# Remaining routed tiles and the last chunk's dense experts interleaved, accumulators opened without zero products, expert offsets from a second table

**Trace summary.** How to read it: one execution, slowest core, us unless ns; L and a number is a source line. 1 busy time by engine, 2 the same in 40 slices (tenths; PEclk the granted TensorE clock), 3 DMA queues, 4 the chain that set the end, 5 groups by cost and what they waited for, 6 DMA issues and landing times.

```text
span 638.2 us, 18074 instructions
## 1 busy us (share of the span) xinstructions
PE 569.3 (89%) x6773; PEld 436.3 (68%) x6871; DVE 491.9 (77%) x1133; ACT 430.6 (67%) x745; POOL 202.5 (32%) x186
## 2 busy tenths in 40 slices
PE   2565899999999997999999999999999998888884
PEld 1354577777777775777777777777777786765553
DVE  6999577787697875768787878787878877676587
ACT  2576798677777764777777677777776775655573
POOL 4787000020020383001102774202027743505440
PEclk9879799999999998999999999999999998999998
DMA  9700666884454444454544655544445512223431
GB/s 255 281 1 2 198 193 208 286 251 140 161 206 163 150 173 175 150 166 150 166 162 146 210 192 179 182 150 167 162 146 204 195 40 80 79 68 92 112 85 51
DMA packets 64645, 98.60 MB, mean 154 GB/s; under 512 B 4120, under 2 KB 45872, under 8 KB 64560
## 3 DMA queue, kind: packets, MB, share of 16 engines
q1 hardware_dynamic: 58592, 87.83, 41.3%
q0 software_dynamic: 3584, 7.35, 3.9%
q10 hardware_dynamic: 2384, 2.26, 1.3%
HBM read 80.63 MB, written 16.78 MB: 153 GB/s over the span
## 4 chain that ended last, share of the span: by engine, by line
PE 67%; issue 10%; DVE 10%; DVEq 5%; ACT 4%; POOL 4%; DMA 1%; ACTq 0%
PE ps_s L746 9%; PE ps_o L802 8%; PE ps_o L806 8%; PE ps_o L804 8%; PE ps_s L741 7%; PE ps_s L744 7%; PE ps_s L745 4%; POOL xs_rows L533 3%; PE ps_y L852 2%; PE ps_y L847 2%; PE ps_z L835 2%; PE ps_y L853 1%; PE ps_t L817 1%; PE ps_y L854 1%; DVE base L1335 1%
## 5 line engine op out<-in xcount | busy, mean ns | idle before, releaser
L620 ACT ACTIVATE e_f<-ps_s 128x512 f32<-128x512 f32 x256 | 152.4, 597 | 102.9 <-PE ps_s L746 100.7
L1115 DVE TENSOR_TENSOR e_l<-e_f,e_h 128x1024 bf16<-128x1024 f32 x128 | 159.5, 1246 | 76.8 <-ACT e_h L622 72.5
L806 PE MATMUL ps_o<-xa,e_l 128*128 128x129 f16 x1024 | 182.6, 222 | 0.0
L802 PE MATMUL ps_o<-xa,e_h 128*128 128x129 f16 x1024 | 182.4, 222 | 0.0
L804 PE MATMUL ps_o<-xl,e_h 128*128 128x128 bf16 x1024 | 182.2, 220 | 0.0
L622 ACT ACTIVATE e_h<-e_f 128x1024 f16<-128x1024 f32 x128 | 135.3, 1057 | 4.0
L802 PEld LDWEIGHTS ps_o<-xa,e_h 128*128 128x128 f16 x1024 | 100.6, 98 | 8.3 <-issue 2.5
L804 PEld LDWEIGHTS ps_o<-xl,e_h 128*128 128x128 f16 x1024 | 101.1, 99 | 5.9
L741 PE MATMUL ps_s<-mask_i,noedge 128*128 128x128 bf16 x1024 | 100.0, 221 | 3.1 <-ACT kqh L596 2.4
L533 POOL DMA_INDIRECT xs_rows<-w_in,idx x56 | 66.1, 1180 | 115.7 <-issue 115.7
L746 PE MATMUL ps_s<-kqh,kql 128*128 128x512 f16 x256 | 97.8, 382 | 5.1 <-issue 0.2
(11 more groups left out here) (211 smaller groups left out, 1035.4 us busy)
## 6 DMA issues: line engine op xcount, KB each, us to landing
adj_in<-in_adj_dram SPq DMA_DIRECT2D x32, 2048.0 KB, 8.9
xs_rows<-xs SPq DMA_DIRECT2D x18, 256.0 KB, 9.0
xs<-xs_rows SPq DMA_DIRECT2D x18, 256.0 KB, 3.0
ys_rows<-w_in SPq DMA_DIRECT2D x18, 256.0 KB, 2.5
base<-in_x_dram SPq DMA_DIRECT2D x4, 512.0 KB, 7.0
out_dram<-base SPq DMA_DIRECT2D x8, 256.0 KB, 2.6
w_in<-in_L_ffn_W_dram ACTq DMA_DIRECT2D x1, 1024.0 KB, 9.3
xs_rows<-w_in,idx POOLq DMA_INDIRECT x56
```

The lines of the kernel that those rows point to most:

```text
L620: A.activation(e_f[:, n % 2, b * CH:(b + 1) * CH], ps_s[:, v % 3, :], ACT.Exp, scale=SC).then_inc(e_ok, 1)
L802: M.matmul(ps_o[:, s, 0:D + 1], e_h[:, u, w], tile(xa, j), start=False, stop=False, skip_group_check=True)
L806: mm = M.matmul(ps_o[:, s, 0:D + 1], e_l[:, u, w], tile(xa, j), start=False, stop=True, skip_group_check=True)
L1115: V.tensor_tensor(e_l[:, u], e_f[:, n % 2], e_h[:, u], ALU.subtract).then_inc(el_ok, 1)
```

**Starting point.**

- median of 3 runs: 642.45 us (640.76 to 642.71)
- profiled execution: 639.96 us, span 638.2 us
- mean granted TensorE clock: 0.978
- TensorE matmul busy: 569.3 us, 89%
- VectorE busy: 491.9 us, 77%
- ScalarE busy: 430.6 us, 67%
- GpSimd busy: 202.5 us, 32%

**Computes.**

```python
# 4096 tokens, D = 128, 8 experts of hidden width 256, adj 4096x4096 int32
def gnn(f, adj, Wq, Wk):
    Qn, Kn = cos_normalize(f @ Wq.T), cos_normalize(f @ Wk.T)
    att = softmax(where(adj > 0, Kn @ Qn.T, -9e15), axis=1)
    any_edge = (adj.sum(1) > 0)[:, None]
    return 0.5 * where(any_edge, att @ f, f) + 0.5 * f

def ffn(x, Wg, bg, bias, W1, b1, W2, b2):
    top, i = top_k(x @ Wg + bg + bias, 2)
    combine = (one_hot(i, 8) * softmax(top)[..., None]).sum(1)
    h = relu(einsum('td,edh->teh', x, W1) + b1)
    y = einsum('teh,ehd->ted', h, W2) + b2
    return einsum('ted,te->td', y, combine)

x = x + gnn(layernorm(x), adj, Wq, Wk)
x = x + ffn(layernorm(x), Wg, bg, bias, W1, b1, W2, b2)
```

**Modification.** After step 128 the schedule runs 23 steps. The first six have one routed tile each; from step 134 on, each step has up to two tiles and one half (256 hidden columns are two halves of 128) of a dense expert, 16 halves in steps 134 to 149. The chunk's transposes and gate move to steps 132 and 134, and the dense stage has two banks for hidden sums where it had four. `keep_busy` issues one matmul where it issued two, and only before step 134. `clear` goes: the first product of a bank in a chunk has start set. Weight columns lie by half and then by expert, and TensorE reads expert offsets already multiplied by 128 from a second table, `owner_w`. Loads of W1, W2 and b1 are split in two by halves.

```diff
+    TURN_7, GATE_7, DENSE_0 = C * S + 4, C * S + 6, C * S + 6
+    HALVES = E_N * FB
...
-                take = 1
+                k = left[0] - FIRST_TILE[g]
+                take = 1 if n0 < DENSE_0 or k % 2 else 2
...
-    TURN_7, GATE_7 = C * S + 8, C * S + 11
+    END = DENSE_0 + HALVES + 1
...
-        return [m for m in range(M_T) if STEP_OF[m] + (1 if STEP_OF[m] < C * S - 1 else LAG) == n]
+        return [m for m in range(M_T) if STEP_OF[m] + (LAG if C * S - 1 <= STEP_OF[m] < DENSE_0 else 1) == n]
+
+    def half_at(n):
+
+        return n - DENSE_0 if 0 <= n - DENSE_0 < HALVES else None
...
-        y_of = [ps_o[:, 0:2, :].rearrange("p s (h d) -> p (s h) d", d=D), ps_y[:]]
-        z_tail = [ps_s[:, b, :] for b in range(3)]
-        d_bank = [ps_s[:, 0, :], ps_s[:, 1, :], ps_s[:, 2, :], ps_z[:]]
+        y_of = [ps_o[:, 2 * b:2 * b + 2, :].rearrange("p s (h d) -> p (s h) d", d=D) for b in range(2)]
+        z_tail = [ps_s[:, 1, :], ps_s[:, 2, :]]
+        d_bank = [ps_s[:, 0, :], ps_z[:]]
+        gate_7 = ps_o[:, 2, 0:SUB * E_N]
...
# ScalarE, the steps after 128
-            for e in range(E_N):
...
+            for n in range(C * S, END):
+                if n == TURN_7:
+                    transposed(LAST)
+                if n == GATE_7 + 2:
+                    gate(LAST)
                 for m in tiles(n):
                     if m in FIRST_TILE:
                         act.wait_ge(idx_ok, FIRST_TILE.index(m) + 1)
                     hidden(m, z_of(m))
+                if half_at(n) is not None:
+                    dense_relu(half_at(n))
                 for m in turned_at(n):
                     turned_rows(m)
...
# TensorE
+                if p == 0 and n > 0:
+                    pe.wait_ge(o_free, n // S)
                 for b in range(PAIR):
                     j = p * PAIR + b
                     for s in range(SUB):
                         w = slice(b * CH + s * P, b * CH + (s + 1) * P)
-                        M.matmul(ps_o[:, s, 0:D + 1], e_h[:, u, w], tile(xa, j), start=False, stop=False,
+                        M.matmul(ps_o[:, s, 0:D + 1], e_h[:, u, w], tile(xa, j),
+                                 start=(j == 0 and s % 2 == 0), stop=False,
...
-                    w = bass.ds((e * FB + f) * P, P)
+                    w = slice(f * E_N * P, (f + 1) * E_N * P)
+                    wh, wl = w1h[:, w][:, bass.ds(e, P)], w1l[:, w][:, bass.ds(e, P)]
...
-            def clear():
-
-                for s in range(0, SUB, 2):
-                    M.matmul(ps_o[:, s:s + 2, :], zero1[:, 0:P], zero1[:].unsqueeze(1).broadcast_to([1, 2, 2 * D]),
-                             start=True, stop=True, skip_group_check=True)
-
             def keep_busy():
 
-                for _ in range(2):
+                for _ in range(1):
...
-                if p == 0:
-                    if c > 0:
-                        pe.wait_ge(o_free, c)
-                    clear()
...
-            for n in range(C * S, STEPS):
+            pe.wait_ge(o_free, C)
+            for n in range(C * S, END):
+                if n == C * S:
+                    for m in tiles(n):
+                        load_owner(m)
                 for m in tiles(n):
-                    if n == C * S:
-                        load_owner(m)
-                    pe.wait_ge(h_ok, m - 2)
+                    if tiles(n - 2):
+                        pe.wait_ge(h_ok, tiles(n - 2)[-1] + 1)
                     hidden(m, z_of(m))
...
+                if half_at(n) is not None:
+                    dense_hidden(half_at(n))
+                for m in tiles(n + 1):
+                    load_owner(m)
                 for m in projected(n):
                     project(m, owners[m])
-            pe.wait_ge(h_ok, M_T)
-            dense_hidden(0)
-            dense_hidden(1)
...
+                if half_at(n - 1) is not None:
+                    dense_project(half_at(n - 1))
+                for m in turned_at(n):
+                    turn_rows(m)
+                if n < GATE_7:
+                    keep_busy()
...
# VectorE
+                V.tensor_scalar(owner_w[:, t], owner_f[:, 0:n_t], float(E_N - 1), float(P), ALU.min, ALU.mult)
...
-            for n in range(C * S, STEPS + 2 + LAG):
...
+            residual(LAST)
+            second_stats(LAST)
+            for n in range(C * S, END + 1):
...
                 for m in tiles(n):
                     hidden(m)
...
+                if half_at(n) is not None:
+                    dense_low(half_at(n))
+                for j in evicted_at(n - 1):
+                    evict(j)
+                p = half_at(n - 2)
+                if p is not None and p % FB == FB - 1:
+                    dense_mix(p // FB)
+                for v in range(V_TAIL, V_ALL):
+                    if n == min(DENSE_0 + 9 + 2 * (v - V_TAIL), END):
+                        mix(v)
```

More of the change, by code:

```diff
@@ L98, in gnn_moe_layer @@
     N_MAIN = sum(len(v) for n, v in at_step.items() if n < C * S)
-    TURN_7, GATE_7 = C * S + 8, C * S + 11
+    END = DENSE_0 + HALVES + 1
+    assert STEPS + 2 + LAG < END
     def tiles(n):
@@ L113, in projected, with rows_at @@
     def projected(n):
-        return [m for m in range(M_T) if STEP_OF[m] + (1 if STEP_OF[m] < C * S - 1 else LAG) == n]
+        return [m for m in range(M_T) if STEP_OF[m] + (LAG if C * S - 1 <= STEP_OF[m] < DENSE_0 else 1) == n]
+    def half_at(n):
+        return n - DENSE_0 if 0 <= n - DENSE_0 < HALVES else None
+    def rows_at(n):
+        return [m for m in range(M_T) if STEP_OF[m] - (3 if STEP_OF[m] <= DENSE_0 else 4) == n]
     def evicted_at(n):
@@ L165, in gnn_moe_layer @@
         ones3 = sb("ones3", [3, P], BF16)
-        zero1 = sb("zero1", [1, 2 * D], F16)
         ident = sb("ident", [P, P], F32)
@@ L192, in gnn_moe_layer @@
         owner = sb("owner", [1, M_T], I32)
+        owner_w = sb("owner_w", [1, M_T], I32)
         idx = sb("idx", [P, 2, sum(NT)], I32)
@@ L351, in gnn_moe_layer, with load_owners @@
                     for g in range(len(GROUPS)) for k in range(0, TILES[g], 4)}
-        def load_owners(engine, ms):
+        def load_owners(engine, table, ms, most):
             _, values = nc.values_load_multi_w_load_instructions(
-                owner[0:1, ms[0]:ms[-1] + 1], engines=(engine,), min_val=0, max_val=E_N - 1,
+                table[0:1, ms[0]:ms[-1] + 1], engines=(engine,), min_val=0, max_val=most,
                 skip_runtime_bounds_check_because="the table is clamped where it is written")
@@ L362, in z_of @@
             n = STEP_OF[m]
-            if n >= C * S:
-                return z_tail[n % 3]
             i = tiles(n).index(m)
-            return ps_z[:, i * FB * P:(i + 1) * FB * P]
+            bank = z_tail[n % 2] if n >= C * S else ps_z
+            return bank[:, i * FB * P:(i + 1) * FB * P]
         def yg_of(v):
@@ L424, in store_out @@
                              base[:, c * SUB:(c + 1) * SUB, :]).then_inc(out_s, 16)
-            sp.wait_ge(wff_in, 32)
+            sp.wait_ge(wff_in, 64)
             load_adj(0)
@@ L434, in clear_rows @@
                              xs[:, 0, 0:1, :].broadcast_to([P, n, 2 * D])).then_inc(cleared, 16)
-            for n in range(-4, STEPS + 2 + LAG):
+            for n in range(-4, END):
                 k = n // QS + 2
@@ L444, in _ @@
                     clear_rows(n)
-                for m in tiles(n + 3):
+                for m in rows_at(n):
                     if m == 0 or PIECE_OF[m] != PIECE_OF[m - 1]:
@@ L456, in _ @@
             for m, v in ((ident, 0.0), (ident_h, 0.0), (ident_b, 0.0), (mask_i, 0.0), (half, -0.5),
-                         (least, LEAST), (ones3, 1.0), (zero1, 0.0)):
+                         (least, LEAST), (ones3, 1.0)):
                 nc.gpsimd.memset(m[:], v).then_inc(k_set, 1)
             nc.gpsimd.memset(xa[:, :, D:D + 1], 2.0).then_inc(k_set, 1)
-            pool.wait_ge(k_set, 9)
+            pool.wait_ge(k_set, 8)
             for m, v in ((ident, 1.0), (ident_h, 1.0), (ident_b, 1.0), (mask_i, MASK)):
@@ L571, in _ @@
             for dst, src in ((wkq_in[:, 0, :], Wk), (wkq_in[:, 1, :], Wq),
-                             (b1_in[:], b1.rearrange("e (b f) -> (e b) f", f=P))):
+                             (b1_in[0:E_N], b1[:, 0:P]), (b1_in[E_N:B], b1[:, P:F])):
                 act.dma_start(dst, src).then_inc(w_in, 16)
@@ L577, in _ @@
                 act.dma_start(dst, src).then_inc(gate_in, 16)
[L578 to L581, removed]
+            for b in range(FB):
+                act.dma_start(w1_in[:].rearrange("p (b e f) -> p b e f", b=FB, e=E_N)[:, b],
+                              W1.rearrange("e d (b f) -> d b e f", f=P)[:, b]).then_inc(wff_in, 16)
+            for b in range(FB):
+                act.dma_start(w2_in[:].rearrange("p (b e d) -> p b e d", b=FB, e=E_N)[:, b],
+                              W2.rearrange("e (b f) d -> f b e d", f=P)[:, b]).then_inc(wff_in, 16)
             act.wait_ge(wt_ps, 1)
@@ L635, in hidden @@
```

(153 more changed lines are left out.)

**Effect.** The edit saved 1.4% of the run time.

The changed kernel takes 631.61 us (629.00 to 632.56), the kernel before, run beside it, 641.61 us (639.73 to 642.71). The ratio is 0.9855, with a 95% interval of 0.9829 to 0.9881: 10 us less, some 1.5%. The profiled execution took 631.62 us with a span of 629.9 us.

What follows compares the result with a forecast made beforehand. TensorE was taken to bound the attention chunks' heads; behind step 128, two successive stages were bound by something other than TensorE's work. 642.45 - 8 (interleave) - 3 (zero products) gave about 632 us, range 625 to 640.

Steps and rivals of the forecast that it cites:

- the tail: Behind step 128, interleaving the routed and dense parts fills each other's waits: about 65 us instead of 73, 8 us less.
- the missing zero products: At the head of each attention chunk, 16 matmuls of about 0.2 us pipelined leave TensorE's path: some 3 us less.
- the offset table: Expert offsets read already multiplied from a second table: counted as nothing.
- the split loads: Weight loads split in two: counted as nothing.
- drains: Behind step 128, estimated 5 to 6 us on top of VectorE's 53 us of work.
- waits that stay: 5 to 6 us: at the tail's start, gate before experts, and at its end, two mixes after the last expert.
- The rival: Eight steps of two tiles and half an expert cost some 6 us instead of 4: about 647 us; chance of slower 0.12.
- gaps at the bias product: They stand as well in the dense stage, which has no register offsets; given as reason for counting table and loads nothing.

**Why the total was met and three of its terms were not.**

The forecast was 632 us against a measured 631.61, as 8 us from the tail, 3 us from the missing zero products, and nothing from the offset table and the split loads. That the total was met is partly luck. Taken singly, the parts add up to 5.6 to 6.5 us and not to 11: the split loads cost 4.5 us and the tail fell short, the offsets gave 1 to 2 us. The forecast started from a kernel before at 642.45 us, the median of three executions, and the changed kernel was measured beside one at 641.61; beside the kernels that have a part of the change put back, the same kernel took 639.63, from which the changed kernel's 631.61 is 8.0 us less.

*The main cause.* The prediction said that two stages run one after the other behind the attention, each with waits that the other's work could fill. The new schedule behind the attention is what made the kernel faster. With it alone, and all else as before, the kernel took 633.16 us, 6.5 us less than before, and the stretch from the last chunk's end to the end of the span fell from 78.1 to 71.7 us. VectorE's work there was 54 to 55 us before and after, and its waits fell from 16.1 to 9.7 us (10.4 in the changed kernel), most on ScalarE's results in each case. That fits the overlap, but the same schedule also leaves out 34 of 40 matmuls that only keep TensorE busy, which lay for 4.3 us on the chain of work that ended last in the tail before, and for 1.3 us after. No run separates the two.

*The tail's size.* The prediction added 5 to 6 us of drains and 5 to 6 us of waits that stay to VectorE's 53 us of work, which is 63 to 65 us, and took the upper end. The term that was mis-sized is the waits: 10.4 us stayed, 4.2 of them ahead of the tiles' casts and 4.5 ahead of the dense low parts. The rest of VectorE's idle time in the tail came to 3.9 us, less than the drains' 5 to 6, so the two terms together were 14.3 us instead of 10 to 12. The tail gave 6.1 us in the changed kernel, 6.4 with the new schedule alone and 7.1 in the changed kernel with the loads put back, not 8; the 1.0 us between the first and the last of these is a fall of TensorE's clock, told below. The prediction put the remaining waits at the tail's ends. Moving the last chunk's statistics behind the first tiles, in the kernel with the loads put back, left a tail of 71.7 us beside 71.0, some 70.7 without the fall of the clock that it has in the tail, so hardly any of them are made at its head by that work. What else makes them isn't shown.

*The rival.* A round of waits of 6 us in each of the eight steps with two tiles didn't come: 28.1 us for these steps is 3.5 us each, with TensorE busy for 25.92, VectorE for 22.84 and ScalarE for 20.72. Two hidden banks were enough.

*The zero products.* Forecast 3 us. With them put back the kernel took 634.26 us, 2.65 more, and chunks 2 to 7 took 0.46 us more each in the mean. TensorE is busy for 90% or more of nearly every slice of the page from the second chunk to the seventh, so two products of some 0.22 us each show in full there. This step held in its total; in the last chunk the products were worth only 0.05 to 0.15 us.

*The loads, counted as nothing.* This is the step that failed outright. With W1, W2 and b1 loaded in one DMA each, their conversions in two halves, and all else as changed, the kernel took 627.07 us, 4.5 us less, and its first chunk ended at 120.76 us instead of 125.36. The prediction counted the split as nothing without a reason of its own; the one that it gives, of gaps at the bias product, bears on the offsets alone. What it left out is that ScalarE issues these loads ahead of its own work: the issue of W2's two loads held ScalarE's queue for 6.88 us where one held it for 0.88, and ScalarE's first activation started at 14.09 us instead of 8.66. TensorE's first product with the weights that this activation writes moved from 13.40 to 16.50 us, 3.1 us later, as did the first chunk's end, from 122.28 to 125.36. The loads landed hardly later: the adjacency's first load, which waits for them, was issued at 18.41 us instead of 17.93. The Trainium skill, "DMA: Bandwidth & Descriptors", section "Issuing engines are not separate DMA queues", says that issuing from several engines saves only the time on the sequencer, "which is usually small relative to the DMA itself". Here it isn't: 6.88 us of issue for two loads, in a group of four that land 9.0 us after issue in the median.

*The offset table, counted as nothing.* The prediction argued from the gap at the bias product, which the dense stage has too. The last chunk, with two tiles a step, is 0.55 to 0.65 us shorter with the table in two pairs of kernels that differ in the table, the column order and, in one pair, the loads (73.84 against 74.39 us, 73.69 against 74.34). The whole kernel is 1.0 us (profiled spans) to 2.0 us (medians) faster with it where nothing else differs. In the last chunk the gain is shown; for the whole kernel its size isn't.

*A part that isn't the change.* The changed kernel's profiled execution has a last chunk 2.3 us shorter than before. Some 1.65 us of it is the clock: in the kernel before and in the changed kernel with the loads put back, the granted clock falls to 0.84 in the last chunk; in the changed kernel it stays at 1.00 there and falls to 0.50 in the tail. The last chunk's part of those two changed kernels is the same, and takes 73.69 us with the fall and 72.04 without; the tail takes 72.0 us with the fall and 71.0 without. In the stretch at 0.50 neighbouring matmuls of 128 columns stand 0.11 us apart, elsewhere 0.055: the two levels of 1.2 and 2.4 GHz. The Trainium skill, "TensorE: Matmul & The Clock Gate", section "Wait — 56ns, not 53.3ns?", gives 106.7 and 55.6 ns for the two, and the trace agrees.

So the parts are 6.5 us for the new schedule, some 2.7 for the zero products and 1 to 2 for the offsets and the column order, less 4.5 for the split loads: 5.6 to 6.5 us in sum. The measured gain was 10 us beside a kernel before at 641.61 us, and is 8.0 beside the 639.63 us that the parts were measured against. The 1.5 to 2.4 us that are left aren't explained; medians of three to seven executions, and falls of the clock that move, leave room for them.

**What to carry to other kernels.**

When two stages follow each other and each leaves the busiest engine waiting on round trips, add up that engine's work over both: it is the floor of an interleave. Not all of the waits above it go: here about two thirds of them remained (10.4 of 16.1 us). Look at which engine issues a DMA whenever its pattern changes: the bytes may not be needed until later, but the issue stands in line ahead of that engine's own work.

**What the runs showed of the hardware.**

The issue of loads held an engine's queue for 6.88 us, and the engine's first activation waited behind it. The queue that ScalarE issues on carried 2,384 packets before and 4,976 after for the same 2.26 MB, and the issue of W2's loads went from 0.88 to 6.88 us. W1's two loads, issued just ahead of them, held the queue for only 1.17 us, so two loads as such don't do it. Whether the number of DMAs in all or that of packets does wasn't tried.

TensorE's granted clock fell several times in every kernel, early on and again near 245 us. Past 260 us each profiled execution shows one more fall before the kernel's last microseconds, but not at a fixed place: in the last chunk in five kernels, in a stretch with TensorE busy for 3.40 to 3.79 of 6 us, and in the tail in two, which kept the whole clock over a last-chunk stretch with 3.75 and 3.79 of 6 us. A fall cost about 1.65 us in the last chunk (73.69 against 72.04) and 1.0 us in the tail (72.0 against 71.0). Differences of a microsecond between single profiled executions are within its reach.
